# The token mean turned ahead of the scores into their PSUM bank, and the early tile map built from the ranks in four steps

**Profiler page.** One profiled execution on the slowest core, in us unless ns is written; L12 is line 12 of the kernel. 1 busy time (PEld: TensorE's weight loads), 2 busy tenths in 40 slices (PEclk: granted clock), 3 DMA queues, 4 the chain that ended last, 5 costly groups with the idle time before them and its releaser, 6 DMA issues.

```text
span 376.8 us, 8336 instructions
## 1 busy us (share of the span) xinstructions
PE 353.0 (94%) x1956; PEld 286.8 (76%) x1957; DVE 295.4 (78%) x1055; ACT 199.4 (53%) x488; POOL 244.2 (65%) x451
## 2 busy tenths in 40 slices
PE   7689999999999999999999999898899999999970
PEld 6578878878878878888877878776688888888860
DVE  3357898898888988988979998787987777777650
ACT  2256667667667667667665766734433444444400
POOL 5136767767767767777775777867756666666330
PEclk9889999999999999999999999999999999999995
DMA  8987998998999999999997979964756544444300
GB/s 210 261 249 195 259 236 245 256 243 239 230 252 255 232 250 251 251 240 249 244 238 213 236 210 127 277 159 124 197 151 183 154 146 149 128 152 137 130 22 0
DMA packets 36066, 75.17 MB, mean 200 GB/s; under 512 B 11090, under 2 KB 15702, under 8 KB 36024
## 3 DMA queue, kind: packets, MB, share of 16 engines
q1 hardware_dynamic: 29208, 58.08, 59.9%
q0 software_dynamic: 6624, 16.58, 14.7%
q10 hardware_dynamic: 192, 0.03, 0.1%
HBM read 59.40 MB, written 17.10 MB: 203 GB/s over the span
## 4 chain that ended last, share of the span: by engine, by line
PE 77%; DVE 7%; DMA 5%; issue 4%; POOL 3%; ACT 1%; POOLq 0%; SPq 0%; DVEq 0%
PE ctx_ps L1185 10%; PE read_both L1251 9%; PE read_both L1252 9%; PE score_ps L1286 8%; PE score_ps L1288 8%; PE score_ps L1287 8%; PE score_ps L1214 5%; PE score_ps L1209 5%; PE score_ps L1211 4%; PE score_ps L1210 4%; PE ctx_ps L1272 4%; DMA x_sb<-mid_rows,take 3%; PE prob_ps L1223 2%; DMA ctx_sb<-in_ctx 2%; PE score_ps L1215 1%
## 5 line engine op out<-in xcount | busy, mean ns | idle before, releaser
L1027 DVE TENSOR_TENSOR ctxT_lo<-ctx_ps,ctxT_hi 128x375 fp32r<-128x375 f32 x95 | 48.7, 540 | 21.0 <-ACT ctxT_hi L688 20.8
L1251 PE MATMUL read_both<-ctx_sb,turned 125*112 125x264 f32 x192 | 59.5, 392 | 0.8 <-DVE lg L890 0.8
L1185 PE MATMUL ctx_ps<-ident,ctx_sb 125*128 125x125 f32 x378 | 57.0, 281 | 2.8 <-DVE ctxT_lo L1027 1.5
L549 POOL TENSOR_TENSOR xnT_lo<-xc,xnT_hi 128x336 fp32r<-128x336 f32 x32 | 28.7, 898 | 47.7 <-ACT xnT_hi L747 47.7
L1286 PE MATMUL score_ps<-w_hi,ctxT_hi 128*128 x140 | 58.1, 415 | 1.1 <-DVE ctxT_lo L967 1.1
L658 POOL DMA_INDIRECT out_rows<-ctx_sb,put x35 | 35.4, 1011 | 35.8 <-DVE take L952 18.0
L1252 PE MATMUL read_both<-ctx_sb,turned 125*112 125x256 f32 x192 | 57.1, 379 | 0.0
L712 ACT ACTIVATE ctxT_hi<-ctx_ps 128x512 fp32r<-128x512 f32 x35 | 20.9, 598 | 66.0 <-PE ctx_ps L1272 66.0
L1288 PE MATMUL score_ps<-w_lo,ctxT_hi 128*128 x140 | 55.3, 395 | 0.0
L1287 PE MATMUL score_ps<-w_hi,ctxT_lo 128*128 x140 | 55.2, 394 | 0.0
L1185 PEld LDWEIGHTS ctx_ps<-ident,ctx_sb 125*128 125x128 f32 x378 | 41.4, 143 | 15.9 <-DVE ctxT_lo L1027 8.0
(11 more groups left out here) (146 smaller groups left out, 807.9 us busy)
## 6 DMA issues: line engine op xcount, KB each, us to landing
ctx_sb<-in_ctx SPq DMA_DIRECT2D x32, 682.5 KB
w_raw<-in_L_ffn_W SPq DMA_DIRECT2D x32, 256.0 KB, 4.3
x_sb<-in_x SPq DMA_DIRECT2D x32, 224.0 KB, 5.9
rn<-in_x_turned SPq DMA_DIRECT2D x32, 224.0 KB, 5.9
mid_rows<-x_sb SPq DMA_DIRECT2D x32, 224.0 KB, 6.0
ctx_sb<-in_ctx SPq DMA_DIRECT2D x32, 79.2 KB
ctx_sb<-in_L_ffn_b SPq DMA_DIRECT2D x8, 256.0 KB, 5.7
li<-token_list SPq DMA_DIRECT2D x35, 2.0 KB, 2.2
```

What stands on the lines that cost most here:

```text
L1027: dve.tensor_tensor(ctxT_lo[:, k, 0:M], ctx_ps(j, k)[:, 0:M], ctxT_hi[:, k, 0:M].bitcast(F32), ALU.subtract).then_inc(ctxT_ok, 1)
L1185: last = pe.transpose(ctx_ps(j, k)[:, c * MP:(c + 1) * MP], ctx_sb[0:MP, MC * j.slot(4) + c, E + k * P:E + (k + 1) * P], ident[0:MP, 0:MP])
L1251: pe.matmul(read_a, weight, values[:, 0:E + HALF], start=(c == 0), stop=(c == MC - 1))
```

**Timings so far.**

| what | before |
|---|---|
| median of 3 (lowest to highest) | 377.49 us (376.82 to 378.29) |
| profiled execution: its time, its span | 378.51 us, 376.8 us |
| TensorE busy | 353.0 us, 94% of the span |
| VectorE busy / ScalarE / GpSimd | 295.4 / 199.4 / 244.2 us |
| first matmul of the scores (L1209) in two neighbouring steady steps | 149.74 and 156.86 us |
| the same in the steps from TAIL+1 on | 201.08, 208.21, 215.47, 222.82, 229.95 us |
| TensorE's idle time found between 40 and 196 us | none |
| TensorE's waits around the turn to the second stage | 2.7 us for ScalarE's `rn`, 0.8 us for `lg` |
| granted TensorE clock, mean | 0.98 |

**Reference program.**

```python
# x: 32 x 112 x 512, ctx: 32 x 375 x 512, 8 experts
x = x + jnp.tanh(g_xattn[0]) * _L0_xattn_ref(_layernorm(x), ctx_2048, mask_BxS2_bk0)
x = x + jnp.tanh(g_ffn[0]) * _L0_ffn_ref(_layernorm(x), L0_ffn_Wg, L0_ffn_W, L0_ffn_b)

def _L0_xattn_ref(hidden_states, memory_tokens, memory_mask):
    scores = jnp.einsum('bsd,bmd->bsm', hidden_states, memory_tokens) * scale
    scores = jnp.where(memory_mask[:, None, :], scores, neg_inf)
    attn = jax.nn.softmax(scores, axis=-1)
    readout = jnp.einsum('bsm,bmd->bsd', attn, memory_tokens)
...
def _L0_ffn_ref(x, Wg, W, b):
    probs = jax.nn.softmax(jnp.einsum('bsh,he->bse', x, Wg), axis=-1)
    idx = jnp.argmax(probs, axis=-1)
...
    out = jnp.einsum('bsed,bse->bsd', jnp.einsum('bsh,ehd->bsed', x, W) + b, combine)
```

**Modification.** The mean of a batch is turned at the head of a step, in front of the scores, into spare columns of the bank that these scores fill, and no longer between the ranks and the read-out into the bank of the ranks. `centre` runs ahead of the first two low parts. The early counts are read from the first row of the ranks' PSUM tile; the count matmul and its waits are gone for the early map. The early map is cut into eleven parts, placed at points in four steps of VectorE where the value waited for lies some instructions back. SyncE waits for the lists and the early map one step later.

```diff
@@ the mean's place
-        mean_ps = small_ps[:, 0:S]
+        def mean_ps(j):
+            return score_ps[(j.at + 1) % 2][:, MG:MG + S]
@@ TensorE
             def turn_mean(j):
                 pe.wait_ge(mv1_ok, j.times(1, 1))
-                if j.at_least(5):
-                    pe.wait_ge(posm_ok, j.times(1, -4))
-                if j.at_least(1):
-                    pe.wait_ge(xc_ok, j.times(1))
-                else:
-                    pe.wait_ge(wg_ok, 1)
-                pe.transpose(mean_ps, mv1[:, j.slot(2), 0:1].to_broadcast([S, P]), ident[0:S, 0:S]).then_inc(mean_mm, 1)
+                if j.at_least(3):
+                    pe.wait_ge(pr_ok, j.times(1, -2))
+                    pe.wait_ge(xc_ok, j.times(1, -1))
+                pe.transpose(mean_ps(j), mv1[:, j.slot(2), 0:1].to_broadcast([S, P]), ident[0:S, 0:S]).then_inc(mean_mm, 1)
...
@@ ranks
-                pe.wait_ge(xc_ok, min(j.at + 4, B))
@@ batch, TensorE
+                if turned.within(B):
+                    turn_mean(turned)
                 if scored.within(B):
                     scores(scored)
-                if at == TAIL:
-                    pe.wait_ge(acc_ok, SNAP + 1)
-                    count()
...
                 if i.plus(-2).within(B):
                     ranks(i.plus(-2))
-                if turned.within(B):
-                    turn_mean(turned)
                 if now.within(B):
                     read_out(now, 0)
-                if at == TAIL:
-                    pe.wait_ge(count_ok, 1)
@@ VectorE, place
-                dve.wait_ge(mean_mm, min(j.at + 5, B))
+                if j.at == SNAP:
+                    early_map(0)
@@ VectorE, batch
-                if at == TAIL:
-                    read_counts(0)
+                if TAIL < at <= TAIL + 3:
+                    early_map((2, 5, 8)[at - TAIL - 1])
                 if i.plus(1).within(B) and at != -1:
                     greatest(i.plus(1))
                     x_logits(i.plus(1))
...
                 if soon.within(B):
+                    centre(soon)
                     low_part(soon, 0)
                     low_part(soon, 1)
-                    centre(soon)
+                if TAIL < at <= TAIL + 3:
+                    early_map((3, 6, 9)[at - TAIL - 1])
                 if gated.within(B):
                     place(gated)
+                if at == TAIL:
+                    early_map(1)
...
+                if TAIL < at <= TAIL + 3:
+                    early_map((4, 7, 10)[at - TAIL - 1])
                 if later.within(B):
                     aggregate1(later)
@@ VectorE, the early map in parts
+            def early_map(part):
+                if part == 0:
+                    dve.tensor_copy(cnt_i[:, :], rank_ps[0:1, :]).then_inc(count_ok, 1)
+                elif part == 1:
+                    dve.wait_ge(count_ok, 1)
+                    dve.tensor_scalar(til_i[:, :], cnt_i[:, :], 7, None, ALU.arith_shift_right).then_inc(count_ok, 1)
+                elif part == 2:
+                    dve.wait_ge(count_ok, 2)
+                    dve.tensor_tensor(til[:, :], til_i[:, :], region_tiles[:, :], ALU.subtract).then_inc(early_map_step, 1)
+                elif part == 3:
+                    early_ahead(2)
+                    dve.tensor_tensor(jump[:, :], done[:, 1:E + 1], til[:, :], ALU.subtract).then_inc(early_map_step, 1)
...
@@ SyncE
-            for s in range(4):
-                sp.wait_ge(list_st[s], 16 * ((SNAP - s + 3) // 4))
-            sp.wait_ge(early_map_ok, 2)
             next_turned(Count(B - 5))
             keep(Count(B - 6))
-            load_list(Count(0))
-            load_list(Count(1))
             next_w(Count(B - 5))
-            load_list(Count(2))
             next_ctx(Count(B - 5))
...
             next_turned(Count(B - 4))
             keep(Count(B - 5))
             next_w(Count(B - 4))
-            load_list(Count(3))
-            load_list(Count(4))
+            for s in range(4):
+                sp.wait_ge(list_st[s], 16 * ((SNAP - s + 3) // 4))
+            sp.wait_ge(early_map_ok, 2)
+            for t in range(4):
+                load_list(Count(t))
```

More of the change, by code:

```diff
@@ L143, in build @@
     WARM, WARM_MORE = 40, 6
-    assert M == MC * MP and MP <= P and KC * S + E <= 512 and REGION >= N + P and B % TURN == 0 and S < P
+    assert M == MC * MP and MP <= P and KC * S + E <= 512 and MG + S <= 512 and REGION >= N + P and B % TURN == 0 and S < P
     assert TAIL + TURN == B and TURN < EARLY < 2 * TURN < TILES
@@ L175, in build @@
         zeros = sb("zeros", [1, P])
+        region_tiles = sb("region_tiles", [1, E])
         w_raw = sb("w_raw", [P, 2, D])
@@ L333, in build, with make_late_map @@
             sem(n) for n in ("take_ok", "put_ok", "rn_ok", "rnT_mm", "rnT_ok", "base_ok", "y_mm", "y_ok"))
-        CONSTS = 15
+        CONSTS = 16
         block = stack.enter_context(nc.Block())
-        def make_map(eng, step, ok, late, part):
-            tiles = TILES - EARLY if late else EARLY
-            first = EARLY if late else 0
+        def make_late_map(eng, step, ok, part):
+            tiles, first = TILES - EARLY, EARLY
             if part == 1:
@@ L362, in make_map @@
             else:
-                if late:
-                    step(eng.tensor_scalar(first_row[:, :], done[:, 0:1], float(P), None, ALU.mult))
-                    step(eng.tensor_scalar(t_jump[:, 0:tiles], t_jump[:, 0:tiles], first_row[:, :], None, ALU.add))
+                step(eng.tensor_scalar(first_row[:, :], done[:, 0:1], float(P), None, ALU.mult))
+                step(eng.tensor_scalar(t_jump[:, 0:tiles], t_jump[:, 0:tiles], first_row[:, :], None, ALU.add))
                 step(eng.tensor_tensor(t_base[:, 0:tiles], tile_row[:, 0:tiles], t_jump[:, 0:tiles], ALU.add))
@@ L370, in make_map @@
                                   ALU.min).then_inc(ok, 1)
-                if not late:
-                    step(eng.tensor_scalar(cum_cut[:, 1:E + 1], cum[:, :], float(EARLY), None, ALU.min))
-                    eng.tensor_tensor(done[:, 0:E], cum_cut[:, 1:E + 1], cum_cut[:, 0:E], ALU.subtract).then_inc(ok, 1)
         @block.sync
@@ L481, in _ @@
             next_w(Count(B - 3))
-            load_list(Count(5))
-            load_list(Count(6))
+            for t in range(4, 7):
+                load_list(Count(t))
             sp.wait_ge(read_mm, B - 2)
@@ L604, in router_constants @@
                 pool.memset(done[:, :], 0.0).then_inc(const, 1)
+                pool.iota(region_tiles[:, :], [[REGION // P, E]], base=0, channel_multiplier=0,
+                          allow_small_or_imprecise_dtypes=True).then_inc(const, 1)
                 pool.memset(cum_cut[:, 0:1], 0.0).then_inc(const, 1)
@@ L989, in finish @@
                                              rows[:, r, :], ALU.mult, ALU.add).then_inc(y_ok, 1)
[L991 to L996, removed]
+            late_steps = [0]
             def late_step(ins):
@@ L1001, in late_step, with read_counts @@
                 dve.wait_ge(late_map_step, late_steps[0])
[L1003 to L1008, removed]
-                dve.tensor_scalar(til_i[:, :], cnt_i[:, :], 7, None, ALU.arith_shift_right).then_inc(count_ok, 1)
+            def read_counts():
+                dve.wait_ge(count_mm, 1)
+                dve.wait_ge(prT_ok, 2 * B)
+                dve.tensor_scalar(cnt_i[:, :], count_ps, float(P - 1), None, ALU.add).then_inc(count_ok, 1)
+                dve.wait_ge(count_ok, 3)
+                dve.tensor_scalar(til_i[:, :], cnt_i[:, :], 7, None, ALU.arith_shift_right).then_inc(count_ok, 1)
@@ new lines, in early_ahead @@
+            def early_ahead(n):
+                if n > 1:
+                    dve.wait_ge(early_map_step, n - 1)
+            def early_map(part):
[10 more added lines that the diff above has]
+                    dve.tensor_tensor(jump[:, :], done[:, 1:E + 1], til[:, :], ALU.subtract).then_inc(early_map_step, 1)
+                    dve.tensor_tensor(left[:, :], til[:, :], done[:, 0:E], ALU.subtract).then_inc(early_map_step, 1)
+                elif part == 4:
+                    early_ahead(4)
+                    dve.tensor_scalar(jump[:, :], jump[:, :], float(P), float(REGION), ALU.mult, ALU.add
+                                      ).then_inc(early_map_step, 1)
+                    dve.tensor_tensor(cum3[:, :, :], upto[:, :, :],
+                                      left[:, :].rearrange("o (f e) -> o f e", f=1).to_broadcast([1, E, E]), ALU.mult
+                                      ).then_inc(early_map_step, 1)
+                elif part == 5:
+                    early_ahead(6)
+                    dve.tensor_reduce(cum[:, :], cum3[:, :, :], AX.X, ALU.add).then_inc(early_map_step, 1)
+                elif part == 6:
+                    early_ahead(7)
+                    dve.tensor_tensor(past[:, 0:EARLY, :], tile_no[:, 0:EARLY, :],
+                                      cum[:, :].rearrange("o (f e) -> o f e", f=1).to_broadcast([1, EARLY, E]), ALU.is_ge
```

(31 more changed lines are left out.)

**Effect.** Slower: a run takes 1.6% more time than it did.

The changed kernel takes 383.33 us (median of four, 381.97 to 384.29) against 377.15 us for the kernel before beside it. The ratio is 1.0158, with a 95% interval of 1.0115 to 1.0201: about 6 us slower. The predicted 376.1 us and its range (373.2 to 378.8) are missed, and so is the direction. Ratios leave out executions over 1.5% slower than the fastest of the same kernel, so a ratio can differ from the quotient of two medians.

What follows compares the result with a forecast made beforehand. TensorE was taken to bound the first stage at 7.12 us a step. Steady pace 0, 1.4 us saved at TAIL, 0.3 us gained at the start and 0.3 us lost at the end gave 376.1 us, range 373.2 to 378.8.

Steps and rivals of the forecast that it cites:

- the mean in front of the scores: Each steady step on TensorE: the mean's transpose ahead of the scores costs about 0.10 us, the time of one such transpose.
- the lists one step later: End of the first stage: the later lists may cost VectorE 0.3 us.
- The steady pace: First stage, 28 steps: the pace stays within 0.05 us of 7.12 us; put at 0 over the 28 steps.
- The centring ahead of the low parts: VectorE, each steady step: centring fills 0.47 us of idle time, the low parts start when they did, the 0.18 us stays.
- The forecast 0.10 us of waiting for GpSimd: First score matmul of each step: its 0.10 us wait goes, the tokens' low part coming over a microsecond earlier.
- The count's stall: At TAIL and two later steps: the old early count's delay of 1.9 us goes.
- The map's small operations: At TAIL, ahead of the low parts: they take back about 0.6 us of the 1.9, leaving 1.4 us saved.
- The opening: At the start: centring before the low parts brings the first scores forward by perhaps 0.3 us.
- The way to end slower that was named: Steady steps: low parts pushed back 0.1 us, the mean's 0.10 us unpaid, giving 381.7 us; slower by over 0.5%: chance 0.12.

**Why the prediction was wrong.**

**The main cause is two terms that the prediction put near nothing: the mean in front of the scores, and the lists one step later.** With the two taken back, and the addition to `acc` at the end of VectorE's step, the ratio to the kernel before fell from 1.0158 to 0.9978 (0.9944 to 1.0013): level with it. The two losses come to more than the 6 us, since the change also saved time elsewhere.

**The mean in front of the scores.** The prediction gave the mean's transpose 0.10 us a step, its own time on TensorE, and let 0.10 us that the scores no longer wait for GpSimd pay for it: nothing net. This step failed. The transpose needs an aggregate that VectorE makes last in its step, and the prediction had no wait for it. Moved back behind the scores (the ranks moved a little with it), on top of the earlier lists and the later addition, it took the kernel from 380.39 to 375.4 us, and the ratio from 1.0108 (1.0071 to 1.0145) to 0.9978. The profiles show the loss in the opening, where no slack has built up. TensorE waits there 1.91 and 1.99 us for the aggregate, and from the scores of batch 0 to those of batch 3 the five profiled kernels with the mean in front took 24.9 to 27.0 us. The two with the old order took 22.1 and 23.7, and the one with the mean behind and the centring early 19.9. The granted clock between 5 and 35 us was mostly lower with it: 0.77 to 0.89, against 0.89 and 0.94 with the old order, and 1.00. At an equal mean clock some 2.8 of the 4.9 us remain, an estimate from few executions. How much of the clock's part the waits bring about is open.

**The lists one step later.** The prediction gave them "perhaps 0.3 us at the end". They cost 2 to 3.5 us, so this term was mis-sized about tenfold. VectorE needs three lists of token rows at the end of its step 28. In the kernel before, the third was issued 7 us ahead of that. Now four stand in a row, each holding SyncE about 1.24 us, and the third is issued more than 1 us after VectorE wanted it. In the trace of the changed kernel VectorE waits 3.3 us for them, TensorE then 2.33 us for VectorE, and the clock falls to 0.66 over a stretch of 5 us; the step takes 11.60 us and not 7.02, and 1.5 us comes back in the second stage. The late lists alone, in the kernel before, made it 1.0057 times as long (2.1 us). In the changed kernel with the later addition, the earlier lists gained 3.55 us (383.94 to 380.39). In the changed kernel itself they took the ratio from 1.0158 to 1.0075, or 3.1 us, but that rests on four of ten executions, and all ten have a median only 1.1 us lower. The numbers for this term were at hand: in the profile page of the kernel before, a list lands 2.2 us after its issue, and its list issues stand 1.1 to 1.3 us apart. Four of them, behind a wait that ends late in the step, cannot land before the step's end.

**The steady pace.** The prediction put it at no change. Measured was 7.19 us for 7.12, or +1.4 us over 22 steps. About half of it stands ahead of the second group of context transposes: 4.55 us from the scores to there, for 4.52. The centring ahead of the low parts was taken to fit into 0.47 us in which VectorE sat idle, but in the kernel before it holds VectorE 0.53 us (154.57 to 155.10), so the low parts start 0.04 us later and TensorE waits for them. The other half stands between that group and the next scores, 2.64 us for 2.60: the mean and its wait. The forecast 0.10 us of waiting for GpSimd did go: with the mean out of the way, 0.08 us was won there. In front of the scores the mean cost more than that. With the wait for the aggregate taken out (the addition to `acc` moved behind it) the pace was still 7.17 us. No run put the centring back alone, so its share is argued from the starts, not shown by a run.

**The step TAIL and the map.** The count's stall was read rightly: it was forecast that 1.9 us go there and in the two steps after it; the step TAIL itself gave back 1.38 us (8.61 to 7.23). The map's small operations were put at 0.6 us. They cost more: the three steps that hold them became 1.63 us longer than before, when two of them still had 0.37 us of map in them, about 2.0 us against a clean pace of 7.12 us. The number of operations isn't the reason. With three of the parts moved away from the time of GpSimd's low part, the same operations made the three steps 7.17, 7.25 and 7.16 us long. They had run against a GpSimd operation and had been held until its end, 0.75 to 0.84 us for work of 0.14 to 0.23.

**The opening.** A gain of 0.3 us was forecast from the earlier centring. The first scores did start 1.34 us sooner (10.71 for 12.05 us), and with the mean back behind the scores they started at 10.03. The gain is real, and the mean's wait used it up and more: by scores 3 the profiled execution of the changed kernel is 0.92 us behind.

**The way to end slower that was named** (low parts pushed back by 0.1 us in each step and the mean unpaid, 381.7 us) had the right places and the wrong size. In the steady steps it brought 1.4 us, not 5.6. That 381.7 us lay outside the stated range, which ended at 378.8. The larger losses were where a term had been waved through.

**What to carry to other kernels.**

Before a load is issued later, write down its new issue time, its landing and the instruction that needs it, and count what each issue holds the queue; on an engine that works through its list in order, one late list of 2 KB stops everything behind it. When an operation moves, look at what it will newly run beside: in these traces a VectorE operation on two SBUF tensors next to a long GpSimd one took as long as the other had left. A value that the last operations of one engine's step make is a bad first input for another's, most of all in the first steps, where no slack has built up. And where the clock differs between executions, compare the mean clocks before dividing a difference of 1% among causes.

**What the runs showed of the hardware.**

- A VectorE operation with both sources in SBUF, met by a GpSimd operation on SBUF tensors, ended with that one to within 0.03 us in the steady step and in the first of the map's steps (0.62 us for 0.21, 0.75 for 0.15); operations with a source in PSUM (the low parts, 0.99 us for two) kept their time beside GpSimd.
- Four list loads of 2 KB in a row stood 1.24 us apart on SyncE. The last of them took 0.35 us to issue, as the load of 256 KB of weights did. Between two of them the kernel only reads the next list's address into a register, which by subtraction leaves an estimated 0.9 us to that; no run took it out.
- List loads arrived behind the store that the same queue had issued before them: at 226.01 us behind 225.13 in one execution, and past 234.3 behind 234.19 in another, where the store took 9.0 us.
- A pause of TensorE of 2.33 us in the late step was followed by a granted clock of 0.66 over 5 us. In the opening the mean granted clock between 5 and 35 us was anywhere from 0.77 to 1.00 in the eight profiled executions. The mean clock of one and the same kernel went from 0.972 to 0.990, and its time from 378.65 to 374.23 us.
